# Slot experts with the weights as the stationary side of the first product, and three pairs of weight buffers

**Profile.** One profiled execution on the slowest core, in us unless ns is written; L12 is line 12 of the kernel. 1 busy time (PEld: TensorE's weight loads), 2 busy tenths in 40 slices (PEclk: granted clock), 3 DMA queues, 4 the chain that ended last, 5 costly groups with the idle time before them and its releaser, 6 DMA issues. The chain is left out here.

```text
span 1493.2 us, 20382 instructions
## 1 busy us (share of the span) xinstructions
PE 786.7 (53%) x7827; PEld 532.9 (36%) x7827; DVE 629.5 (42%) x1162; ACT 302.4 (20%) x473; POOL 347.0 (23%) x320
## 2 busy tenths in 40 slices
PE   6927966058899865040058760004780047656653
PEld 2415724046777754030046650002440026322322
DVE  6644389845676635878011111201233522211112
ACT  1212343024545422100012220001120022211110
POOL 4010000043454400115620007772007600000000
PEclk9976988558999976565578885557895565878877
DMA  8040200084000003000769992116992274989873
GB/s 265 1 95 1 23 21 0 11 323 190 0 0 0 0 18 95 0 0 31 235 189 296 304 356 58 47 51 206 394 331 74 55 222 176 418 343 382 368 287 82
DMA packets 109850, 222.08 MB, mean 149 GB/s; under 512 B 31728, under 2 KB 77888, under 8 KB 105184
## 3 DMA queue, kind: packets, MB, share of 16 engines
q1 hardware_dynamic: 75024, 177.12, 34.0%
q10 hardware_dynamic: 26832, 28.20, 5.8%
q0 software_dynamic: 7936, 16.00, 3.9%
HBM read 166.88 MB, written 54.39 MB: 148 GB/s over the span
## 5 line engine op out<-in xcount | busy, mean ns | idle before, releaser
L1601 PE MATMUL psT<-keep_ident,rd_xb 128*96 128x128 f32 (+1 forms) x336 | 68.4, 321 | 259.0 <-DMA rd_xb<-g_slots 149.1
L1706 DVE COPY rd_yb<-psO 128x256 f32<-128x256 f32 (+1 forms) x112 | 55.0, 491 | 275.1 <-PE psO L1625 275.1
L1652 ACT ACTIVATE rd_xT<-psT 96x512 f32<-96x512 f32 (+1 forms) x112 | 53.8, 488 | 455.0 <-PE psT L1601 437.8
L1601 PEld LDWEIGHTS psT<-keep_ident,rd_xb 128*96 128x96 f32 (+1 forms) x336 | 37.8, 145 | 290.2 <-DMA rd_xb<-g_slots 155.5
L1939 PE MATMUL pss<-w_s,hT_s 128*32 128x192 f32 x768 | 55.4, 464 | 59.0 <-DMA w_s<-in_slot_w 59.0
L1550 POOL DMA_INDIRECT rd_got<-f_slots,keep_pos x48 | 47.0, 980 | 149.0 <-DMA f_slots<-rd_yb 134.7
L1625 PE MATMUL psO<-rd_ws,rd_xT 96*64 96x128 f32 (+1 forms) x768 | 74.9, 334 | 5.7 <-ACT rd_xT L1652 5.2
L1550 POOL DMA_INDIRECT rd_got<-r_slots,keep_pos x48 | 50.6, 1055 | 116.6 <-DMA r_slots<-rd_yb 102.3
L959 PE MATMUL psY<-S,mix 128*96 128x288 f32 x192 | 62.5, 486 | 10.6 <-DVE GX L1100 10.6
L1939 PEld LDWEIGHTS pss<-w_s,hT_s 128*32 128x32 f32 x768 | 32.4, 154 | 84.8 <-DMA w_s<-in_slot_w 68.6
L1920 PE MATMUL pss<-w_s,xst_s 128*32 128x384 f32 x512 | 51.6, 551 | 18.2 <-DMA w_s<-in_slot_w 16.3
(11 more groups left out here) (350 smaller groups left out, 1725.6 us busy)
## 6 DMA issues: line engine op xcount, KB each, us to landing
w_s<-in_slot_w SPq DMA_DIRECT2D x32, 2304.0 KB, 20.4
x_slots<-zeros SPq DMA_DIRECT2D x12, 896.0 KB, 12.5
rd_xb<-x_slots SPq DMA_DIRECT2D x28, 384.0 KB, 14.1
r_slots<-rd_yb ACTq DMA_DIRECT2D x28, 384.0 KB, 6.3
rd_ws<-in_f_static SPq DMA_DIRECT2D x20, 384.0 KB, 13.9
rd_ws<-in_r_static SPq DMA_DIRECT2D x20, 384.0 KB, 10.5
g_slots<-zeros SPq DMA_DIRECT2D x8, 896.0 KB, 19.7
f_slots<-rd_yb ACTq DMA_DIRECT2D x28, 256.0 KB, 7.8
```

The costliest lines, as they stand in the source:

```text
L1601: last = nc.tensor.transpose(psT[n % 4][0:hw, 128 * (parts * j + c):128 * (parts * j + c + 1)], xb[G % ROWBUFS][:, lo:lo + hw], ident[:])
L1652: nc.scalar.activation(xT[n % 4][0:HW[bank], 0:cols], psT[n % 4][0:HW[bank], 0:cols], ACT.Copy).then_inc(t_sb, 1)
L1706: op.tensor_copy(yb[G % ROWBUFS][:, cols * h:cols * h + cols], psO[n % 4][:, 0:cols]).then_inc(y_sb, 1)
```

**Old kernel.**

| | before |
|---|---|
| device time, median of 3 (lowest to highest) | 1497.83 us (1496.72 to 1501.14) |
| the profiled execution: its time, its span | 1494.92 us, 1493.2 us |
| mean granted clock of TensorE, as a share of full speed | 0.745 |
| busy over the whole span: PE, PEld, DVE, ACT, POOL | 53%, 36%, 42%, 20%, 23% |
| `first` (L1920): 512 matmul instructions, 512 weight loads | 51.6 us, 17.3 us busy |
| `turned` (L1929): 96 transposes | 17.1 us busy |
| `second` (L1939): 768 instructions | 55.4 us busy |
| copies of `hidden` (L2056): 32 on VectorE | 16.4 us busy |
| loads of slot weights: 32 issues of 2304 KB | 20.4 us each from issue to landing (median) |

**Task.**

```python
def _L1_ffn_ref(x, phi, scale, w1, b1, w2, b2):
    xn = _l2norm(x, axis=2)                       # [32, 48, 192]
    phin = scale * _l2norm(phi, axis=0)           # [192, 64, 1]
    logits = jnp.einsum('bmd,dnp->bmnp', xn, phin)
    d = jax.nn.softmax(logits, axis=1)
    c = jax.nn.softmax(logits.reshape(b_, m_, n_ * p_), axis=-1).reshape(b_, m_, n_, p_)
    xs = jnp.einsum('bmd,bmnp->bnpd', xn, d)      # 64 slots of 32 rows x 192
    h = jax.nn.gelu(jnp.einsum('bnpd,ndh->bnph', xs, w1) + b1[None, :, None, :], approximate=False)
    ys = jnp.einsum('bnph,nhd->bnpd', h, w2) + b2[None, :, None, :]
    y = jnp.einsum('bnpd,bmnp->bmd', ys, c)
    return y
```

**Patch.**

- The first products have the weights as the stationary side: for each of six chunks of 128 hidden features and each of four experts, two matmuls with 128 stationary columns of weights and 32 moving columns of `xsT`. The product comes out with the hidden features on the partitions, as `second` wants it.
- The transposes, the copies of `hidden`, `xst` and GpSimd's packing are gone. VectorE adds the bias straight from PSUM; the first products alternate between two pairs of PSUM banks.
- There are three pairs of weight buffers for two; `yall` shares its memory with `xn`. Experts are taken in their own order (four neighbours per turn), and the host lays out weights and biases to match.
- The loops over turns are unrolled on all engines.

```diff
-        xsT = sb("xsT", [128, 2, 2, SLOTS // 2, B])
-        xst = [sb(f"xst{u}", [128, 2, 2, EPT // 2, B]) for u in range(2)]
-        w1 = [sb(f"w1{u}", [128, EPT // 2 * 3, SHID]) for u in range(2)]
-        w2 = [sb(f"w2{u}", [128, EPT * HCH, D]) for u in range(2)]
+        xsT = sb("xsT", [128, SLOTS // 2, 4, B])
+        WBUFS = 3
+        w1 = [sb(f"w1{u}", [128, EPT // 2 * 3, SHID]) for u in range(WBUFS)]
+        w2 = [sb(f"w2{u}", [128, EPT * HCH, D]) for u in range(WBUFS)]
...
+            for j in range(WBUFS):
+                load_first(j)
+                load_second(j)
+
+            sp.wait_ge(q["h_ps"], 1)
+            load_first(WBUFS)
+            for j in range(TURNS):
+                if j + 1 + WBUFS < TURNS:
+                    sp.wait_ge(q["h_ps"], j + 2)
+                    load_first(j + 1 + WBUFS)
                 sp.wait_ge(q["y_sb"], j + 1)
...
+                sp.dma_start(y_turns[j], yall[:, j, :]).then_inc(q["y_st"], 16)
+                if j + WBUFS < TURNS:
+                    load_second(j + WBUFS)
...
-            def first(j, n, u):
-
-
-                pe.wait_ge(w1_ld[u], n * 16 + 16)
-                pe.wait_ge(q["xst"], j + 1)
-                for c in range(2):
-                    for k in range(2):
-                        for e in range(EPT):
-                            kind, i = divmod(e, 2)
-                            last = nc.tensor.matmul(ps[c][B * e:B * e + B, 0:SHID // 2], xst[u][:, kind, k, i, :],
-                                                    w1[u][:, 3 * i + kind + k, SHID // 2 * c:SHID // 2 * (c + 1)],
-                                                    start=(k == 0), stop=(k == 1))
+            def first(j):
+
+                u = j % WBUFS
+                pe.wait_ge(w1_ld[u], 16 * (j // WBUFS + 1))
+                if j >= 2:
+                    pe.wait_ge(q["h_pre"], j - 1)
+                for c in range(HCH):
+                    for e in range(EPT):
+                        i, odd = divmod(e, 2)
+                        x, at = xsT[:, EPT // 2 * j + i], 128 * (c % 3) + B * e
+                        parts = ((1, 2), (2, 3)) if odd else ((0, 0), (1, 1))
+                        for n, (chunk, k) in enumerate(parts):
+                            last = nc.tensor.matmul(ps[2 * (j % 2) + c // 3][:, at:at + B],
+                                                    w1[u][:, 3 * i + chunk, 128 * c:128 * c + 128], x[:, k, :],
+                                                    start=(n == 0), stop=(n == 1))
                 last.then_inc(q["h_ps"], 1)
 
-            def turned(j):
-
-                pe.wait_ge(q["h_sb"], j + 1)
-                for c in range(HCH):
-                    last = nc.tensor.transpose(ps[2 + c // 3][:, 128 * (c % 3):128 * (c % 3) + 128],
-                                               hrow[:, c // 3, 128 * (c % 3):128 * (c % 3) + 128], ident[:])
-                last.then_inc(q["ht_ps"], 1)
...
-            first(0, 0, 0)
-            with pe.Fori(0, TURNS // 2 - 1) as i:
-                for u in range(2):
-                    turned(i * 2 + u)
-                    first(i * 2 + (u + 1), i + u, 1 - u)
-                    second(i * 2 + u, i, u)
...
+            first(0)
+            for j in range(TURNS):
+                if j + 1 < TURNS:
+                    first(j + 1)
+                second(j)
```

More of the change, by code:

```diff
@@ L1765, in slots @@
         h, xT, ident = keep["h"], keep["xT"], keep["ident"]
-        xn = sb("xn", [HALF, PAIRS, D])
+        yall = sb("yall", [128, SLOTS // EPT, D])
+        xn = yall[0:HALF]
         ones = sb("ones", [HALF, HALF])
@@ L1773, in slots @@
         CT = sb("CT", [128, PAIRS, PAIR])
-        xsT = sb("xsT", [128, 2, 2, SLOTS // 2, B])
-        xst = [sb(f"xst{u}", [128, 2, 2, EPT // 2, B]) for u in range(2)]
-        w1 = [sb(f"w1{u}", [128, EPT // 2 * 3, SHID]) for u in range(2)]
-        w2 = [sb(f"w2{u}", [128, EPT * HCH, D]) for u in range(2)]
+        xsT = sb("xsT", [128, SLOTS // 2, 4, B])
+        WBUFS = 3
+        w1 = [sb(f"w1{u}", [128, EPT // 2 * 3, SHID]) for u in range(WBUFS)]
+        w2 = [sb(f"w2{u}", [128, EPT * HCH, D]) for u in range(WBUFS)]
         b1, b2 = sb("b1", [128, SLOTS, HCH]), sb("b2", [128, D])
-        hrow, hT = sb("hrow", [128, 2, HALF * 4]), sb("hT", [128, HCH, EPT, B])
-        yall = sb("yall", [128, SLOTS // EPT, D])
+        hT = sb("hT", [128, HCH, EPT, B])
         ys = w2[0][:, 0:PAIRS, :]
@@ L1784, in slots @@
         names = ("h_in phi_in c_in xn_in set_up dve p_sq p_ps p_std phin lt_ps lt_sb ln_ps "
-                 "ln_sb d_sub d_exp c_sub c_exp d_nrm dt_ps d_sb c_nrm ct_ps ct_sb xs_ps xs_sb xst h_ps h_sb ht_ps h_pre h_act y_ps y_sb "
+                 "ln_sb d_sub d_exp c_sub c_exp d_nrm dt_ps d_sb c_nrm ct_ps ct_sb xs_ps xs_sb h_ps h_pre h_act y_ps y_sb "
                  "y_st ys_in ys_sb f_ps f_sb stored halves").split()
         q = {n: phase.sem("sl_" + n) for n in names}
-        w1_ld, w2_ld = ([phase.sem(f"sl_w{n}{u}") for u in range(2)] for n in (1, 2))
+        w1_ld, w2_ld = ([phase.sem(f"sl_w{n}{u}") for u in range(WBUFS)] for n in (1, 2))
         TURNS = SLOTS // EPT
         top, low, all_ = slice(0, 64), slice(64, 128), slice(0, 128)
-        XS = ((0, slice(0, 128), all_, 0), (1, slice(128, D), top, 0),
-              (1, slice(0, 64), low, SLOTS // 2), (2, slice(64, D), all_, SLOTS // 2))
-        y_turns = y_dram.rearrange("(t j i) b d -> j t (i b) d", t=2, i=EPT // 2)
+        XS = ((0, slice(0, 128), all_, 0), (1, slice(128, D), top, 0), (1, slice(0, 64), low, 1), (2, slice(64, D), all_, 1))
+        y_turns = y_dram.rearrange("(j e) b d -> j (e b) d", e=EPT)
         scope = ctx.enter_context(ExitStack())
@@ L1807, in _ @@
                 sp.dma_start(b2[SLOTS * bb:SLOTS * bb + SLOTS, :], t["slot_b2"]).then_inc(q["c_in"], 16)
-            sp.dma_start(xn[:], xn_dram.rearrange("(r p) d -> p r d", p=PAIR)).then_inc(q["xn_in"], 16)
+            sp.dma_start(xn, xn_dram.rearrange("(r p) d -> p r d", p=PAIR)).then_inc(q["xn_in"], 16)
             sp.dma_start(h[:], h_dram.rearrange("(r p) d -> p r d", p=PAIR)).then_inc(q["h_in"], 16)
-            def load_first(n, u):
-                sp.dma_start(w1[u][:].rearrange("p c n -> p (c n)"),
-                             t["slot_w1"][bass.ds(n, 1)].rearrange("j p n -> p (j n)")).then_inc(w1_ld[u], 16)
@@ L1817, in load_second @@
[L1817 to L1821, removed]
-                sp.wait_ge(q["y_sb"], j + 1)
-                sp.dma_start(y_turns[bass.ds(j, 1)].rearrange("j t r d -> (j t) r d"),
-                             yall[:, bass.ds(j, 1), :].rearrange("p j d -> p (j d)")).then_inc(q["y_st"], 16)
-            for u in range(2):
-                load_first(u, u)
-                load_second(u, u)
@@ L1830, in _ @@
[L1830 to L1842, removed]
@@ L1843, in _, with load_first, load_second @@
-            for u in range(2):
-                store(TURNS - 2 + u)
+            def load_first(j):
+                sp.dma_start(w1[j % WBUFS][:].rearrange("p c n -> p (c n)"), t["slot_w1"][j]).then_inc(w1_ld[j % WBUFS], 16)
+            def load_second(j):
+                sp.dma_start(w2[j % WBUFS][:].rearrange("p c n -> p (c n)"), t["slot_w2"][j]).then_inc(w2_ld[j % WBUFS], 16)
+            for j in range(WBUFS):
+                load_first(j)
+                load_second(j)
+            sp.wait_ge(q["h_ps"], 1)
@@ L1856, in _ @@
         def _(pool):
[L1857 to L1871, removed]
+            nc.gpsimd.memset(xsT[64:128, :, 1, :], 0.0).then_inc(q["halves"], 1)
+            nc.gpsimd.memset(xsT[0:64, :, 2, :], 0.0).then_inc(q["halves"], 1)
         @block.tensor
@@ L1903, in _ @@
             for g in range(2):
-                for bank_, cols, rows, lo in XS:
+                for bank_, cols, rows, odd in XS:
                     for j in range(8):
@@ L1907, in _ @@
                         last = nc.tensor.matmul(ps[2 * bank_ + g][rows, 64 * j:64 * j + 64], xn[:, r, cols],
-                                                Dp[:, r, :, lo:lo + SLOTS // 2], start=True, stop=True)
+                                                Dp[:, r, :, odd:SLOTS:2], start=True, stop=True)
                     last.then_inc(q["xs_ps"], 1)
-            def first(j, n, u):
-                pe.wait_ge(w1_ld[u], n * 16 + 16)
-                pe.wait_ge(q["xst"], j + 1)
-                for c in range(2):
-                    for k in range(2):
-                        for e in range(EPT):
-                            kind, i = divmod(e, 2)
-                            last = nc.tensor.matmul(ps[c][B * e:B * e + B, 0:SHID // 2], xst[u][:, kind, k, i, :],
-                                                    w1[u][:, 3 * i + kind + k, SHID // 2 * c:SHID // 2 * (c + 1)],
-                                                    start=(k == 0), stop=(k == 1))
-                last.then_inc(q["h_ps"], 1)
@@ L1925, in turned @@
-            def turned(j):
-                pe.wait_ge(q["h_sb"], j + 1)
```

(50 more changed lines are left out.)

**Estimate beforehand.** TensorE was to bound the slot turns: sixteen at half clock, 24.5 us each, make 392 us, 191 us more than before, 1689 us; about 50 us given back by the clock leaves 1640 us, range 1520 to 1705.

**After the run.** Run time went up by 10.1%.

| | before | after |
|---|---|---|
| device time, median (lowest to highest), 4 runs each | 1499.49 us (1496.72 to 1508.60) | 1652.37 us (1649.11 to 1655.65) |
| ratio after/before, 95% interval | | 1.1008 (1.0955 to 1.1061) |
| span of the profiled execution | 1493.2 us | 1650.1 us |
| mean granted clock over the span | 0.745 | 0.698 |

What follows compares the result with a forecast made beforehand.

Steps and rivals of the forecast that it cites:

- TensorE takes over from the transfers: Slot turns: bound before by weight transfers, 13.0 us per turn; TensorE was expected to become the limit, voiding the prefetch gain.
- The width of the weights sets the price, 213 ns at half clock: First products: 128 stationary columns cost 213 ns per instruction, read from L1907; 32 moving columns instead of 64 don't lower it.
- The new products do not hold the clock: First products: with fewer moving columns than L1907, which ran at half clock, they were not expected to raise the clock.
- The rival: Slot turns: second products raise the clock, first ones hold it; 10.2 + 2.2 us per turn, about 1495 us; chance of faster 0.12.
- A turn at half clock, 24.5 us: Slot turns: 96 first-product instructions, 20.4 us, plus 4.1 us of second products; sixteen turns 392 us.
- What the clock gives back: After each run of second products: full clock for a few microseconds, about 3 us per turn, 50 us in all.

**Why the prediction was right, and where its sizes were off.**

The main cause: the first products of the changed kernel run on TensorE mostly at half clock (mean granted clock of the slot turns 0.57), at 214 ns there for each of 96 instructions per turn, which is the time of loading 128 stationary float32 columns; TensorE became the limit of the slot turns, and these grew from 199.3 to 355.3 us, while the whole went from 1499.49 to 1652.37 us.

- **TensorE takes over from the transfers: right.** Predicted was that the third pair of buffers would then count for nothing. In the changed kernel with two pairs the time was 1651.32 us, and no product waited for a transfer. With the old products, the third pair alone gave 1489.15 us, a ratio of 0.9922 (0.9897 to 0.9946) to the kernel before.
- **The width of the weights sets the price, 213 ns at half clock: right.** It was taken from an earlier product with 128 stationary and 64 moving columns; the new one with 32 moving columns measured 214 ns (41.17 us for 192). Half the width took 108 ns at half clock; four times the moving columns took 114 ns at full clock. The Trainium skill, page TensorE: Matmul & The Clock Gate, section on LDWEIGHTS, says that a load's time goes with its columns and not its rows, and gives columns / 1.2 ns. That it goes with the columns agrees (214 ns for 128, 108 ns for 64). The figure, 107 ns for 128, does not agree at half clock: each of the two instructions of a float32 matmul took 214 ns here, and the measurement decides.
- **The new products do not hold the clock: right.** The granted clock was 0.50 for the whole 41.17 us of the 192 first products that open the slot turns, with TensorE busy throughout by the records; it rose after most runs of second products and fell again within the next first ones. With 128 moving columns for 32, the same weights and as many instructions, it rose during the first products and stayed at 1.00, and the kernel took 1509.49 us. So about 143 of the 153 us hang on the clock. The prediction reasoned from few moving columns alone, and that is not the whole: with the same 32 moving columns and 64 stationary ones for 128, the first products did not raise the clock either (0.50 for 20.6 us), but between second products they ran at 1.00 for all of their 5.71 us. What else decides stays open. The rival, that the second products raise the clock and the first ones hold it, gave a turn of 12.4 us and about 1495 us; a turn at full clock measured 13.0 us (10.91 + 2.09, with 128 moving columns), so its price was near, but its condition did not hold.
- **A turn at half clock, 24.5 us: right.** 20.62 us of first products and 4.00 us of second ones were measured in a turn in which the clock stayed at half throughout.
- **What the clock gives back: too large.** Predicted were a few microseconds of full clock after each run of second products, 3 us per turn, 50 us in all. A turn was 21.8 us on average, 2.8 us less than at half clock, but the first two turns' first products, which no second product precedes, got nothing, and after two of the later runs of second products the clock did not rise at all. Sixteen turns at half clock would be 394 us; measured were 355.3 us, which include 2.3 us of waiting for the Gelu at the end, so about 41 us came back. That term carries most of the 12 us between 1640 and 1652 us.

How the loss is made up, by the length of the sixteen turns: 199.3 us before; 186.0 us with three pairs of buffers and the old products; 355.3 us with the new products too; and about 213 us (1266.4 to the end of the last second products at 1479.1 us) with the new products and four times the moving columns, at full clock. The new products cost 169 us against the same buffers, 142 us of it by the clock. The rest, about 27 us, fits a TensorE that needs 13.0 us for each turn even at full clock: with the old products and three pairs of buffers it needed 5.6 us at full clock for a turn whose weights were there (0.87 us of transposes, 2.72 and 1.99 us of products). So the change removed 0.87 us of transposes per turn on TensorE, and the copies beside them, and more than doubled TensorE's turn.

The profile of the kernel before did not show the price: over the whole span it had 53% for PE and 36% for weight loads. The Trainium skill, page Perfetto Trace Analysis, section Identifying the Most-Contended Engine, advises to judge how near TensorE is to its limit by its useful work and by the busy share of the weight loads, and not by that of the matmuls. In the slot turns the share of the weight loads rose from 31% to 92% as TensorE became the limit, which agrees; that of the matmuls rose too, from 61% to 99%, so this case does not tell the two apart.

**What to carry to other kernels.**

Before turning a product around, count the stationary columns to be loaded per turn, priced from the nearest row of the same width at the clock of that row, and not only the transposes and copies saved. Weights that serve 32 moving columns each are the wrong side to load: here the orientation with the small inputs stationary and 384 columns moving cost 2.8 us per turn for the first products at full clock, the other one 15.3 to 20.6 us in the changed kernel, and 10.9 us at full clock with four times the moving columns. Ask also which clock the new mix will hold, since it decided 142 of 169 us. The 2.8 us are this line of the chain before:

```profile
1276.08 2.79 PE pss L1920 x32
```

**What else the runs showed.**

- Four times the moving columns in the first products, so four times the work, made the changed kernel 143 us faster (1652.37 to 1509.49 us), as the clock rose and stayed full.
- With 64 stationary and 32 moving columns the first products did not raise the clock in 20.6 us (0.50), but ran at 1.00 for the 5.71 us shown once the second products had raised it; with 128 stationary columns they lost it. No run tells whether they would have held it longer alone, as second products came again after those 5.71 us.
- A third pair of buffers under the old products left the mean rate of the transfers at 339 GB/s and saved one turn, 13.3 us, though stretches of the same run moved over 420 GB/s; the queue was taken up by issues of up to 13 us. What holds them back stays open.
